# The last four heads of an attention block by way of values already multiplied by w_o (Trainium2, eight cores)

## The chip, the cores and the metric

The program runs on the 8 cores of one Trainium2 chip. Each core computes one element of the batch and sends nothing to another. The metric is the device time of the slowest core, in microseconds, smaller is better.

## The reference

One macaron block on x of shape (8, 256, 128); a core holds 256 rows of 128 features.

```python
x = x + 0.5 * ffn(layernorm(x))
x = x + attention(layernorm(x))
x = x + 0.5 * ffn(layernorm(x))
```

`ffn` expands 128 features to 512, applies a butterfly of 9 stages, gelu, a second butterfly and a contraction to 128. Its weights are the same in both places. The attention has 16 heads of 8 features, is causal, and adds the heads *before* the output projection, which all heads share:

```python
scores = where(causal, einsum("bhqd,bhkd->bhqk", Q, K) / sqrt(8), -1e5)
A = softmax(scores)
Z = einsum("bhqk,bhkd->bhqd", A, V)
out = einsum("bhsd,de->bse", Z, WO) + 16 * bO      # WO is 8 x 128
```

## The kernel before

The 256 rows are two halves `u` of 128 (0 and 1). The kernel runs in four stages: the butterflies are folded into two dense weights; the first feed-forward runs; the attention; the second feed-forward. Every engine has its own list of instructions written out in order, and semaphores tie them together. There is no planner: an instruction starts when it stands first on its engine and its waits are met. TensorE is filled with matmuls on constant data between stages (`warm`, 128x512 bf16).

Between the first feed-forward and the attention, `warm(8)` stands ahead of the transpose of the normalised half 0 (`transposed_x(1, 0)`), and ScalarE copies it to XNT. Keys and queries of half 0 follow (`keys(0)`, `queries(0)`), then the transpose of half 1, the second stack's keys and the values of half 0, `warm(2)`, and `keys(1)`, `queries(1)`. ScalarE writes each of them out with its bias (`high_k`, `high_q`), and VectorE writes what was rounded away (`low_k`, `low_q`). Keys are then masked by head into KM by VectorE, ScalarE, GpSimd and a DMA.

The attention walks over `UNITS`, which are (half of the queries, group of 4 heads), cut into 13 steps of at most 512 columns, here called step 0 to 12. Step i is made of

- `scores(i)` on TensorE (a mask matmul and two f32r matmuls), L1001 and L1004, into one of three banks;
- `maxima(i)` on VectorE, L765; `exps(i)` on ScalarE, L541, into PX;
- `transposed_p(i)` on TensorE, L1025, one transpose to a tile of 128 columns, two steps later;
- `copy_p(i)` to PT on VectorE (L773) or, for steps 1, 4, 7 and 10, on ScalarE (L549);
- and, where a unit ends, `pv(n)` three steps later (L1043), a copy of its result to OT, `transposed_o(n)` (L1072), and `zh(n)` on VectorE, which divides by the sums (L782, L785) into ZH.

The last group of half 1, heads 12 to 15, is split. Heads 12 and 13 (step 10) are a unit of their own and go the whole way through `pv`, OT and ZH. Heads 14 and 15 (steps 11 and 12) go by `pv_head` (L1055), a copy to OH on ScalarE (L561), and `projected_head` (L1064), and `add_head` (L793) adds each to the residual of half 1, scaled by its sum's reciprocal. All of ZH of a half is transposed (`transposed_z`, L1076), copied to ZT and multiplied by w_o (`projected_z`, L1083). VectorE adds that to the residual, which gives X[2] of half 0 (L721) and of half 1 (L846). Each half's statistics then go to GpSimd's power (L370), and the normalised rows to the transpose, the copy to XNT (half 0 by L445, half 1 by L851) and the up-projection L916 of the second feed-forward.

Values of all heads lie in VS with 32 columns to a head; the sum of a row of probabilities comes from a column of ones there, or, for heads 14 and 15, from the accumulator of the exponential.

PSUM has eight banks P0 to P7. In the attention P3, P4, P5 take the scores, P6 and P7 the transposes, and P0, P1, P2 what `pv` and `transposed_o` write.

Of the kernel before, what the change touches and what calls it, by code (L numbers as in the profile page):

```python
# [14 lines left out]
DH = D // H  # L15
# [28 lines left out]
LAST_HEADS = [r for i in LAST_STEPS for r in STEPS[i][1]]  # L44
Z_ROWS = (D, D - len(LAST_HEADS) * DH)
# [9 lines left out]
PT_ON_SCALAR = (1, 4, 7, 10)  # L55
PV_AFTER = 3
FOLD_AFTER = 5
OT_ON_VECTOR = LAST - 2
WARMUP = 11
WARM_LN = (8, 1, 2)  # L60
# [5 lines left out]
COLS = 40  # L66
# [54 lines left out]
def build(nc, x, tables, w_exp, w_con, w_qk, w_v, w_o, cols, rows, out):  # L121
    ctx = ExitStack()
    with ctx:
# [43 lines left out]
        WO = sb("WO", [128, 2, D])  # L167
# [22 lines left out]
        PX = sb("PX", [128, 2, 512])  # L190
# [5 lines left out]
        OH = sb("OH", [128, len(LAST_HEADS), 128])  # L196
# [9 lines left out]
        wv_in = sem("wv_in")  # L206
        wo_in = sem("wo_in")
# [66 lines left out]
        ot_dve = sem("ot_dve")  # L274
# [4 lines left out]
        zt_ready = sem("zt_ready")  # L279
# [3 lines left out]
        oh_ready = sem("oh_ready")  # L283
# [9 lines left out]
        FFN_UP = ((P[0], P[1], P[2], P[3]), (P[3], P[4], P[5], P[6]))  # L293
        FFN_DOWN = ((P[4], P[6]), (P[2], P[0]))

        XNT_BANK = (None, (P[5], P[5]), (P[2], P[1]))
        ZT_BANK = (P[2], P[1])
        WO_BANK = (P[2], P[1])

        OH_BANK = (P[5][:, 0:128], P[3][:, 0:128])  # L300
        HEAD_OUT = (P[5][:, 256:256 + D], P[3][:, 256:256 + D])

        K_AT = (P[1][:, 0:128], P[2][:, 0:128], P[7][:, 0:S])
        Q_AT = (P[0][:, 0:128], P[3][:, 0:128], P[0][:, 0:S])
# [6 lines left out]
        OT_BANK = (P[1], P[0], P[2])  # L311
# [4 lines left out]
        def _(sp):  # L316
# [7 lines left out]
            sp.dma_start(WO[:, :, :].rearrange("p n e -> p (n e)"), w_o).then_inc(wo_in, 16)  # L324
# [12 lines left out]
        def _(pool):  # L337
# [88 lines left out]
            for u in range(U):  # L426
                add_bias(1, u, BOH[:, :])

# [6 lines left out]
        def _(act):  # L435
# [86 lines left out]

            copy_xnt(1, 0)
# [10 lines left out]
            def exps(i):  # L534
                if i >= 2:
                    act.wait_ge(pt_done, i - 1)
                act.wait_ge(nm_ready, i + 1)
                heads = len(STEPS[i][1])
                keys = width(i) // heads
                for n in range(heads):  # L540
                    ins = act.activation(PX[:, i % 2, n * keys:(n + 1) * keys], S_BANK[i % 3][:, n * keys:(n + 1) * keys],  # L541
                                         ACT.Exp, bias=NM[:, i % 3, n:n + 1],
                                         accum_out=PSUMS[:, i - LAST_STEPS[0]:i - LAST_STEPS[0] + 1] if i in LAST_STEPS else None)
                ins.then_inc(exp_done, 1)

# [11 lines left out]
            def copy_head(k):  # L557

                rows = quadrant(LAST_HEADS[k])
                act.wait_ge(pv_done, LAST + k + 1)  # L560
                act.activation(OH[rows, k, :], OH_BANK[k][rows, :], ACT.Copy).then_inc(oh_ready, 1)  # L561

            for i in range(len(STEPS) + 1):
                if i < len(STEPS):
                    exps(i)
# [3 lines left out]
                if unit_ends(i - PV_AFTER) not in (None, OT_ON_VECTOR) and i < len(STEPS):  # L569
# [643 lines left out]
```

## Time and profile before

| | us |
|---|---|
| median of 3 runs | 55.4 (55.22 to 55.41) |
| the profiled execution | 55.19 |
| span of its slowest core (first to last instruction) | 53.6 |
| spans of all cores | 52.9 to 53.6 |
| TensorE busy in the span | 47.8 (89%) |
| ScalarE, VectorE, GpSimd busy | 37.0, 33.5, 25.6 |
| granted TensorE clock, mean of every core | 1.000 (the level of 2.4 GHz) |

The profile is that of one execution on the slowest core. Times count from the span's start; the execution's own time is 1.6 us more than the span. A group "PE" is a matmul, "PEld" the load of its weights, which can run while the matmul ahead is still at work. An f32 matmul shows as two rows of each, a transpose as one.

### The profile page before, as it was taken

Reading aid. Unit: us, or ns where it says so; the run is one execution under the profiler, and the core shown is the slowest. Engines: PE = TensorE matmul, PEld = TensorE weight load, DVE = VectorE, ACT = ScalarE, POOL = GpSimd, SP = SyncE. Lnnn points to the kernel's source line nnn. Section 1 sums busy time; section 2 is a strip of 40 time slices with the busy share of each in tenths; the row PEclk is TensorE's granted clock in tenths of the full one; section 3 lists DMA queues with packets and bytes.
Section 4 is the critical chain, followed back from the end, with each engine's and each line's share of the span. In section 5 each row is a group of like instructions: output and inputs, shape, how many; then the busy total and the mean of one; then the engine's idle time right before and its main releaser. Section 6 shows DMA issues by size and latency. Waiting matters only on the chain.

```text
span 53.6 us, 1458 instructions; the slowest of 8 cores (52.9 to 53.6 us)
## 1 busy us (share of the span) xinstructions
PE 47.8 (89%) x351; PEld 34.6 (64%) x354; DVE 33.5 (62%) x108; ACT 37.0 (69%) x108; POOL 25.6 (48%) x57
## 2 busy tenths in 40 slices
PE   1999987998999979897999999999999998699920
PEld 1333975897899347673667768767785665398910
DVE  0529956939905725599978963994999676522220
ACT  0829469798499128779989769988777877372800
POOL 3796199099794521999999960000000007160000
PEclk9999999999999999999999999999999999999999
DMA  0397969000000000000000000000000000000011
GB/s 0 61 292 85 277 165 272 27 0 6 0 6 18 0 0 0 0 0 0 6 12 12 12 6 12 0 0 0 0 0 12 6 0 0 0 0 6 0 49 49
DMA packets 1720, 1.87 MB, mean 35 GB/s; under 512 B 368, under 2 KB 1200, under 8 KB 1712
## 3 DMA queue, kind: packets, MB, share of 16 engines
q1 hardware_dynamic: 1568, 1.76, 13.4%
q8 instruction: 3, 0.05, 0.4%
q14 instruction: 5, 0.04, 0.3%
q10 hardware_dynamic: 144, 0.02, 0.2%
HBM read 1.58 MB, written 0.13 MB: 32 GB/s over the span
## 4 chain that ended last, share of the span: by engine, by line
PE 70%; ACT 9%; DVE 8%; issue 6%; POOL 1%; DVEq 0%; ACTq 0%; POOLq 0%
PE P L860 13%; PE P L1025 11%; PE P L1004 9%; PE P L925 7%; PE P L1043 7%; PE P L916 6%; PE P L1001 3%; PE P L904 3%; PE P L935 3%; ACT PX L541 2%; PE P L1072 2%; PE P L878 2%; DVE DN L672 1%; ACT KS L508 1%; DVE NM L765 1%
## 5 line engine op out<-in xcount | busy, mean ns | idle before, releaser
L541 ACT ACTIVATE PX<-P,NM 128x128 f32<-128x128 f32 (+1 forms) x32 | 11.3, 421 | 1.6 <-DVE NM L765 1.2
L765 DVE TENSOR_REDUCE NM<-P 128x2 f32<-128x512 f32 (+2 forms) x13 | 8.3, 645 | 2.8 <-PE P L1004 2.6
L421 POOL TENSOR_SCALAR KM<-KS,HM 128x128 fp32r<-128x128 f32 (+1 forms) x13 | 9.0, 718 | 2.1 <-DVE KS L735 2.1
L370 POOL TENSOR_TENSOR RS<-MV,HALF 128x1 f32<-128x1 f32 x4 | 2.2, 560 | 15.2 <-DVE MV L614 15.2
L860 PE MATMUL P<-const-bfloat16-1.0 128*128 128x512 bf16 x23 | 8.1, 500 | 1.2 <-PEq L1173 1.1
L1004 PE MATMUL P<-KM,QP 128*128 128x512 f32 (+1 forms) x26 | 9.1, 435 | 0.0
L1025 PE MATMUL P<-IDF,PX 128*128 128x128 f32 x48 | 7.5, 275 | 0.3 <-ACT PX L541 0.3
L1025 PEld LDWEIGHTS P<-IDF,PX 128*128 128x128 f32 x48 | 5.6, 140 | 2.5 <-issue 1.7
L493 ACT ACTIVATE HT<-P,BUP 128x128 f32<-128x128 f32 x16 | 4.8, 366 | 1.8 <-PE P L916 1.7
L860 PEld LDWEIGHTS P<-const-bfloat16-1.0 128*128 128x128 bf16 x25 | 2.9, 120 | 4.3 <-issue 3.5
L773 DVE COPY PT<-P 128x512 f32<-128x512 f32 (+1 forms) x9 | 5.5, 616 | 0.0
L916 PE MATMUL P<-XNT,WUP 128*128 128x128 f32 x32 | 4.5, 280 | 0.1
L925 PE MATMUL P<-WDN,HT 128*128 128x128 f32 x32 | 4.6, 282 | 0.0
L916 PEld LDWEIGHTS P<-XNT,WUP 128*128 128x128 f32 x32 | 4.0, 191 | 0.8 <-issue 0.8
L1004 PEld LDWEIGHTS P<-KM,QP 128*128 128x128 f32 x26 | 4.3, 194 | 0.2
L1043 PE MATMUL P<-PT,VS 128*32 128x128 f32 x88 | 4.3, 281 | 0.0
L925 PEld LDWEIGHTS P<-WDN,HT 128*128 128x128 f32 x32 | 4.1, 191 | 0.2
L1001 PE MATMUL P<-MSK,IDB 128*128 128x256 bf16 (+2 forms) x12 | 3.5, 295 | 0.2 <-ACT KM L521 0.2
L450 ACT ACTIVATE DIAG<-IDF,COL 128x128 f32<-128x128 f32 x8 | 2.6, 394 | 1.1 <-DMA COL<-cols 1.1
L549 ACT ACTIVATE PT<-P 128x512 f32<-128x512 f32 x4 | 2.4, 597 | 1.1 <-PE P L1025 1.0
L400 POOL TENSOR_SCALAR PARTD<-DN,COL 128x128 f32<-128x128 f32 x4 | 2.5, 632 | 1.4 <-DVE DN L672 1.4
L1043 PEld LDWEIGHTS P<-PT,VS 128*32 128x32 f32 x88 | 2.1, 108 | 1.3 <-issue 1.3
(116 smaller groups left out, 87.5 us busy)
## 6 DMA issues: line engine op xcount, KB each, us to landing
WEXP<-w_exp SPq DMA_DIRECT2D x1, 258.0 KB, 3.3
WCON<-w_con SPq DMA_DIRECT2D x1, 256.0 KB, 6.0
WQK<-w_qk SPq DMA_DIRECT2D x1, 256.0 KB, 6.2
ROW<-rows SPq DMA_DIRECT2D x1, 256.0 KB, 6.1
TAB<-tables SPq DMA_DIRECT2D x1, 176.0 KB, 2.8
X<-x SPq DMA_DIRECT2D x1, 128.0 KB, 4.5
WO<-w_o SPq DMA_DIRECT2D x1, 128.0 KB, 6.0
KM<-KS SPq DMA_DIRECT2D x8, 8.0 KB
```

The costliest lines, as they stand in the source:

```text
L421: pool.tensor_scalar(KM[:, h, at], KS[:, h // HPS, at], HM[:, h % HPS:h % HPS + 1], None, ALU.mult).then_inc(km_pool, 1)
L493: act.activation(HT[:, c, u * 128:(u + 1) * 128], FFN_UP[n][k][:, 0:128], ACT.Gelu, bias=BUP[:, c:c + 1])\
L541: ins = act.activation(PX[:, i % 2, n * keys:(n + 1) * keys], S_BANK[i % 3][:, n * keys:(n + 1) * keys], ACT.Exp, bias=NM[:, i % 3, n:n + ...
L765: dve.tensor_reduce(NM[:, i % 3, 0:n], S_BANK[i % 3][:, 0:width(i)].rearrange("p (n k) -> p n k", n=n), AX.X, ALU.max, negate=True).then_i ...
L773: dve.tensor_copy(PT[:, i % PT_BUFS, 0:width(i) // 128, :], PT_BANK[i % 2][:, 0:width(i)].rearrange("p (n q) -> p n q", q=128)).then_inc(p ...
L860: pe.matmul(bank[:, :], ONES[:, 0:128], ONES, start=True, stop=True)
L916: pe.matmul(FFN_UP[n][k][:, 0:128], WUP[:, c * 128:(c + 1) * 128], XNT[:, u * 128:(u + 1) * 128], start=True, stop=True).then_inc(up_done, 1)
L925: ins = pe.matmul(FFN_DOWN[n][u][:, 0:D], HT[:, c, u * 128:(u + 1) * 128], WDN[:, c, :], start=k == 0, stop=k == C - 1)
L1001: pe.matmul(by_tile[:, 1::2, :] if u else by_tile, IDB[:, :], MSK[:, 0:len(heads), :], start=True, stop=False, skip_group_check=True)
L1004: ins = pe.matmul(ps[:, 0:width(i)], QP[:, a, part, u * 128:(u + 1) * 128], KM[:, HPG * g + heads.start:HPG * g + heads.stop, 0:(u + 1) * ...
L1025: ins = pe.transpose(PT_BANK[i % 2][:, n * 128:(n + 1) * 128], PX[:, i % 2, n * 128:(n + 1) * 128], IDF[:, :])
L1043: ins = pe.matmul(OT_BANK[n % 3][quadrant(r), 0:128], VS[:, keys, HPG * g + r, :], PT[:, i % PT_BUFS, (r - heads.start) * (u + 1) + keys, ...
```

## The change

Since all heads share w_o, the product of a head's probabilities with V and then with w_o is the product with V w_o, which can be made ahead. The change does so for heads 12 to 15 of half 1.

- **Ahead of the attention.** `heads_through_wo` multiplies w_v of each of the four heads (loaded as WVT, 8 x 512, by a DMA of its own) by w_o: four f32 matmuls 128x128 at the place of two of the eight warm-ups. ScalarE copies the 128x512 result to WVO. `values_through_wo(0)` multiplies the normalised rows of half 0 by WVO, one f32 matmul 128x512, at the place of `warm(2)`; `values_through_wo(1)` does so for half 1, in the loop behind `scores(2)`. VectorE copies both to VW, at steps 4 and 5 (`copy_vw`, 128x512 each).
- **The last four heads.** Step 10 leaves the unit path. Each head is now PT times VW straight into 128 columns of PSUM (`out_of_head`, two f32 matmuls 128x128). Heads 12 and 15 are added with their reciprocal sums by `add_head`. Heads 13 and 14 are scaled earlier: their probabilities are transposed by an ordinary f32 matmul with a diagonal of the reciprocal sums, which GpSimd makes (DG), so that their outputs and the projection of ZH of half 1 add up in one PSUM region. The values' bias for these heads comes from 32 rows of ZT that GpSimd fills early.
- **Engines and order in the tail.** Steps 10, 11 and 12 are all copied to PT by ScalarE, behind the copy of ZT of half 0; ScalarE no longer copies OH; VectorE copies ZT of half 1. The exponentials of step 10 now write accumulators too. The copy of OT that VectorE made goes to ScalarE. The unit of heads 12 and 13 (its `pv`, OT copy, `transposed_o`, `zh`) is gone. `scores(12)` stands ahead of the transposes of step 10. PX has 3 buffers in place of 2.
- **Banks and waits.** `pv(n)` cycles through P0, P2, P1 in place of P1, P0, P2. `values_through_wo` writes P2 and P1. So `pv(1)` and `pv(2)` wait for the two `copy_vw`, and `pv(0)` waits for `low_q(2)`, whose source is P0 (before, `pv(1)` did). `keys(1)`, `queries(1)` and `queries(2)` wait for the low parts before them.
- **Second feed-forward.** The transpose of half 1 stands ahead of the first down-projection instead of behind it.

```diff
-UNITS = [(0, 0), (1, 0), (0, 1), (1, 1), (0, 2), (0, 3), (1, 2), (1, 3), (1, 3)]
+UNITS = [(0, 0), (1, 0), (0, 1), (1, 1), (0, 2), (0, 3), (1, 2), (1, 3)]
-PT_ON_SCALAR = (1, 4, 7, 10)
+PT_ON_SCALAR = (1, 4, 7, 10, 11, 12)
-WARM_LN = (8, 1, 2)
+WARM_LN = (6, 1)
-        OT_BANK = (P[1], P[0], P[2])
+        OT_BANK = (P[0], P[2], P[1])
...
+            pool.tensor_scalar(ZT[:, 128:S], IDF[:, :], 0.0, COL[:, COL_BV:COL_BV + 1], ALU.mult, ALU.add).then_inc(bv_ready, 1)
...
+            for k, head in enumerate(SCALED):
+                pool.wait_ge(rh_ready, k + 1)
+                pool.tensor_scalar(DG[:, k, :], IDF[:, :], RH[:, head:head + 1], None, ALU.mult).then_inc(dg_ready, 1)
...
+            act.wait_ge(wvo_done, 1)
+            act.activation(WVO[:, :, :].rearrange("p n e -> p (n e)"), WVO_BANK[:, :], ACT.Copy).then_inc(wvo_ready, 1)
...
+            def copy_vw(u):
+
+                dve.wait_ge(vw_done, u + 1)
+                dve.tensor_copy(VW[:, u, :, :].rearrange("p n e -> p (n e)"), VW_BANK[u][:, :]).then_inc(vw_ready, 1)
+
+            def sums_inverted(i):
+
+                heads = slice(STEPS[i][1].start, STEPS[i][1].stop)
+                dve.wait_ge(exp_done, i + 1)
+                dve.reciprocal(RH[:, heads], PSUMS[:, heads]).then_inc(rh_ready, 1)
...
+            def heads_through_wo():
+
+                pe.wait_ge(wo_in, 16)
+                pe.wait_ge(wvt_in, 16)
+                for n in range(len(LAST_HEADS)):
+                    ins = pe.matmul(WVO_BANK[:, n * D:(n + 1) * D], WVT[:, n, :], WO[0:DH, :], start=True, stop=True)
+                ins.then_inc(wvo_done, 1)
+
+            def values_through_wo(u):
+
+                pe.matmul(VW_BANK[u][:, :], XNT[:, u * 128:(u + 1) * 128], WVO[:, :, :].rearrange("p n e -> p (n e)"),
+                          start=True, stop=True).then_inc(vw_done, 1)
...
+            def scaled_tile(i, n, bank):
+
+                at = slice(n * 128, (n + 1) * 128)
+                k = SCALED.index(STEPS[i][1].start + n // U)
+                return pe.matmul(bank[:, at], PX[:, i % 3, at], DG[:, k, :], start=True, stop=True, skip_group_check=True)
...
-                elif n == 1:
                     pe.wait_ge(q_low, 3)
+                else:
+                    pe.wait_ge(vw_ready, n)
...
+            def out_of_head(i, n, bank, start, stop):
+
+                r = STEPS[i][1].start + n
                 for keys in range(U):
+                    ins = pe.matmul(bank, PT[:, i % PT_BUFS, n * U + keys, :], VW[:, keys, LAST_HEADS.index(r), :],
+                                    start=start and keys == 0, stop=stop and keys == U - 1, skip_group_check=True)
+                return ins
```

On TensorE, between the first feed-forward and step 0, the list before read as follows (L860 is a warm-up, L871 the transpose of a half, L954, L958, L962 and L965 keys, queries, second keys and values):

```order
L925 MATMUL P<-WDN,HT 128x128 x8
L860 MATMUL P<-const-bfloat16-1.0 128x512 x8
L871 MATMUL P<-IDF,XN 128x128
L860 MATMUL P<-const-bfloat16-1.0 128x512
L954 MATMUL P<-XNT,WQK 128x128
L958 MATMUL P<-XNT,WQS 128x128
L871 MATMUL P<-IDF,XN 128x128
L962 MATMUL P<-XNT,WQK 128x128
L965 MATMUL P<-WV,XNT 128x128
L860 MATMUL P<-const-bfloat16-1.0 128x512 x2
L954 MATMUL P<-XNT,WQK 128x128
```

and of the changed kernel (L870 the warm-up, L881 the transpose, L979 `heads_through_wo`, L984 `values_through_wo`):

```order
L935 MATMUL P<-WDN,HT 128x128 x8
L979 MATMUL P<-WO,WVT 128x128 x4
L870 MATMUL P<-const-bfloat16-1.0 128x512 x6
L881 MATMUL P<-IDF,XN 128x128
L870 MATMUL P<-const-bfloat16-1.0 128x512
L964 MATMUL P<-XNT,WQK 128x128
L968 MATMUL P<-XNT,WQS 128x128
L881 MATMUL P<-IDF,XN 128x128
L972 MATMUL P<-XNT,WQK 128x128
L988 MATMUL P<-WV,XNT 128x128
L984 MATMUL P<-WVO,XNT 128x512
L964 MATMUL P<-XNT,WQK 128x128
```

Four matmuls came in for two warm-ups ahead of the first transpose, and one f32 matmul of 512 columns for two warm-ups ahead of `keys(1)`.

On VectorE, from `low_q(2)` to the maxima of step 6 the changed kernel has these (L756 `low_q`, L779 `maxima`, L787 `copy_p`, L805 `copy_vw`, L796 and L799 `zh`; with what each waits for):

```order
L756 SCALAR_TENSOR_TENSOR QP<-P,BQS,QP 128x256 [waits q_high]
L779 TENSOR_REDUCE NM<-P 128x4 [waits s_done]
L779 TENSOR_REDUCE NM<-P 128x2 [waits s_done]
L787 COPY PT<-P 128x512 [waits pt_done]
L805 COPY VW<-P 128x512 [waits vw_done]
L779 TENSOR_REDUCE NM<-P 128x2 [waits s_done]
L796 RECIPROCAL RL<-P 128x4 [waits ott_done]
L787 COPY PT<-P 128x512 [waits pt_done]
L799 TENSOR_TENSOR ZH<-P,RL 128x32 [waits rl_ready]
L805 COPY VW<-P 128x512 [waits vw_done]
```

The two L805 rows are new; the maxima of steps 5 and 6 stand right behind them, and the rest keeps its order.

On TensorE, the tail of the list before, from the `pv` of heads 8 to 11 on (L1043 `pv`, L1055 `pv_head`, L1064 `projected_head`, L1076 `transposed_z`, L1083 `projected_z`):

```order
L1043 MATMUL P<-PT,VS 32x128 x8
L1025 MATMUL P<-IDF,PX 128x128 x2
L1043 MATMUL P<-PT,VS 32x128 x4
L1076 MATMUL P<-IDF,ZH 128x128
L1025 MATMUL P<-IDF,PX 128x128 x2
L1072 MATMUL P<-IDF,OT 128x128
L1072 MATMUL P<-IDF,OT 128x64
L1055 MATMUL P<-PT,VS 32x128 x2
L1083 MATMUL P<-WO,ZT 128x128
L1055 MATMUL P<-PT,VS 32x128 x2
L1076 MATMUL P<-IDF,ZH 112x128
L1064 MATMUL P<-WO,OH 128x128 x2
```

and now (L1082 `pv`, L1064 the scaled transposes, L1058 the plain ones, L1091 `out_of_head`, L1102 `transposed_z`, L1145 and L1155 the projections of ZT):

```order
L1082 MATMUL P<-PT,VS 32x128 x8
L1064 MATMUL P<-DG,PX 128x128 x2
L1102 MATMUL P<-IDF,ZH 128x128
L1064 MATMUL P<-DG,PX 128x128 x2
L1058 MATMUL P<-IDF,PX 128x128 x2
L1098 MATMUL P<-IDF,OT 128x128
L1145 MATMUL P<-WO,ZT 128x128
L1091 MATMUL P<-VW,PT 128x128 x4
L1102 MATMUL P<-IDF,ZH 96x128
L1091 MATMUL P<-VW,PT 128x128 x4
L1155 MATMUL P<-WO,ZT 128x128
```

The eight small matmuls with VS for heads 12 to 15 and the two projections of a head made room for eight matmuls of 128 columns with VW, and four transposes became matmuls with DG.

## Rows read from the trace of the kernel before

**Rows 1.** The chain that ended last, by time: start us, us, what.
```profile
14.61 0.89 PE P L916 x8
...
19.03 0.13 PE P L871
...
21.75 0.35 ACT KS L508
...
25.30 0.63 PE P L1025 x4
...
28.25 0.44 PE P L1025 x4
...
41.07 0.56 PE P L1043 x8
...
42.98 0.43 PE P L1083 x2
```

**Rows 2.** The timeline ahead of step 1: start, us, engine, work [idle before].
```profile
17.01 1.52 PEld L860 LDWEIGHTS P<-const-bfloat16-1.0 128*128 128x128 bf16 x8
...
18.36 0.34 DVE L618 TENSOR_SCALAR XN<-X,MV,RS 128x128 f32<-128x128 f32 x1
...
20.74 0.28 ACT L445 ACTIVATE XNT<-P 128x128 f32<-128x128 f32 x1
...
21.18 0.44 PE L954 MATMUL P<-XNT,WQK 128*128 128x128 f32 x2
...
23.21 0.60 PE L958 MATMUL P<-XNT,WQS 128*128 128x256 f32 x2
...
23.64 0.27 PE L1001 MATMUL P<-MSK,IDB 128*128 128x256 bf16 x1
```

**Rows 3.** The timeline of steps 2 to 6.
```profile
24.27 0.71 PE L1004 MATMUL P<-KM,QP 128*128 128x512 f32 x2
...
26.04 0.69 DVE L773 COPY PT<-P 128x512 f32<-128x512 f32 x1
...
26.76 0.48 DVE L742 SCALAR_TENSOR_TENSOR QP<-P,BQS,QP 128x256 fp32r<-128x256 f32 x1
27.14 0.16 PEld L1043 LDWEIGHTS P<-PT,VS 128*32 128x32 f32 x8 [0.17 <-issue]
...
28.36 0.69 DVE L765 TENSOR_REDUCE NM<-P 128x2 f32<-128x512 f32 x1 [0.51 <-PE P L1004]
...
29.89 0.38 PEld L1043 LDWEIGHTS P<-PT,VS 128*32 128x32 f32 x16 [0.17 <-issue]
...
30.25 0.66 DVE L773 COPY PT<-P 128x512 f32<-128x512 f32 x1
...
31.44 0.69 DVE L765 TENSOR_REDUCE NM<-P 128x4 f32<-128x512 f32 x1 [0.43 <-PE P L1004]
31.70 0.16 PEld L1043 LDWEIGHTS P<-PT,VS 128*32 128x32 f32 x8 [0.17 <-issue]
```

**Rows 4.** TensorE from 40.1 to 45.4 us by line and shape: busy us, mean ns.
```profile
L1055 PE MATMUL P<-PT,VS 128*32 128x128 f32 x8 | 1.2, 275 | 0.0
...
L1064 PE MATMUL P<-WO,OH 32*128 32x128 f32 x4 | 0.8, 314 | 0.0
```

**Rows 5.** GpSimd over the whole span by line and shape.
```profile
L421 POOL TENSOR_SCALAR KM<-KS,HM 128x128 fp32r<-128x128 f32 x9 | 5.4, 622 | 2.1 <-DVE KS L735 2.1
```

**Rows 6.** The timeline of the tail.
```profile
41.09 0.19 ACT L541 ACTIVATION_READ_ACCUMULATOR PX<-P,NM 128x1 f32 x1
...
42.02 1.28 ACT L574 ACT_TABLE_LOAD   x1
...
44.58 0.40 ACT L580 ACTIVATE NX<-X,MV 128x128 f32<-128x128 f32 x1
...
45.63 0.29 DVE L846 TENSOR_TENSOR X<-XB,P 128x128 f32<-128x128 f32 x1
...
48.89 0.91 PE L916 MATMUL P<-XNT,WUP 128*128 128x128 f32 x6
```

More of the change, by code:

```diff
@@ L118, in quadrant, with build @@
     return slice(QUAD * r, QUAD * (r + 1))
-def build(nc, x, tables, w_exp, w_con, w_qk, w_v, w_o, cols, rows, out):
+def build(nc, x, tables, w_exp, w_con, w_qk, w_v, w_vt, w_o, cols, rows, out):
     ctx = ExitStack()
@@ L825, in _ @@
                     low_q(2)
[L826 to L834 removed]
+                if i in (4, 5):
+                    copy_vw(i - 4)
+            sums_inverted(LAST_STEPS[2])
             zh(LAST - 1)
@@ L1097, in _ @@
                     pv(unit_ends(i - PV_AFTER))
-            before, last = LAST_STEPS
-            transposed_p(before)
+            two, third, fourth = LAST_STEPS
+            scores(fourth)
+            transposed_o(LAST - 2)
+            wait_pt(two - 2)
+            pe.wait_ge(exp_done, two + 1)
+            for n in range(U):
+                transposed_tile(two, n, PT_BANK[two % 2])
             pv(LAST - 1)
+            pe.wait_ge(dg_ready, 1)
+            for n in range(U, 2 * U):
+                ins = scaled_tile(two, n, PT_BANK[two % 2])
+            ins.then_inc(pt_done, 1)
             transposed_z(0)
-            transposed_p(last)
-            transposed_o(LAST - 2)
-            transposed_o(LAST - 1)
-            pv_head(before)
-            projected_z(0)
-            pv_head(last)
-            transposed_z(1)
-            projected_head(before)
-            projected_head(last)
-            projected_z(1)
+            pe.wait_ge(exp_done, third + 1)
+            pe.wait_ge(dg_ready, 2)
+            for n in range(U):
+                ins = scaled_tile(third, n, PT_BANK[third % 2])
+            ins.then_inc(pt_done, 1)
+            pe.wait_ge(exp_done, fourth + 1)
+            for n in range(U):
+                ins = transposed_tile(fourth, n, LAST_PT_BANK)
+            ins.then_inc(pt_done, 1)
+            transposed_o(LAST - 1)
+            pe.wait_ge(zt_act, 1)
+            pe.matmul(WO_BANK[0], ZT[:, 0:128], WO[:, :], start=True, stop=True).then_inc(wo_done, 1)
+            pe.wait_ge(pt_act, pt_copies(two, True))
+            out_of_head(two, 0, FIRST_OUT, True, True).then_inc(head_done, 1)
+            out_of_head(two, 1, WO_BANK[1], True, False)
+            transposed_z(1)
+            pe.wait_ge(pt_act, pt_copies(third, True))
+            out_of_head(third, 0, WO_BANK[1], False, False)
+            pe.wait_ge(pt_act, pt_copies(fourth, True))
+            out_of_head(fourth, 0, LAST_OUT, True, True).then_inc(head_done, 1)
+            pe.wait_ge(zt_dve, 1)
+            pe.matmul(WO_BANK[1], ZT[:, 128:S], WO[:, :], start=False, stop=True, skip_group_check=True).then_inc(wo_done, 1)
             warm(WARM_END[0], P[7])
```

189 lines of the change are left out of this document (87 added, 102 removed).

## The prediction, made before the changed kernel ran

> **What bounds the kernel now.** I read the chain that ended last first. From 25.30 us, the transposes of step 0, to 43.4 it is TensorE without one piece of another engine [rows 1]: in the attention every TensorE microsecond counts, and so does every wait put in front of it. Ahead of 25.3 the chain hops: the transpose of half 0 behind the warm-ups (19.03), the write-out of K of half 1 by ScalarE at 21.75, masks, maxima, exponentials of step 0. After 43.4 it hops again, through both halves' statistics. Then I read the timeline at each place where the change puts work, to see what slack is there. So the questions are: does the preparation fit into gaps, and does the tail get shorter by more than what does not fit?
>
> **Unit prices.** Eight rows of f32 matmul take 0.89 us in the chain [rows 1], so one f32 matmul of 128 columns (two rows) costs 0.22. Four transposes take 0.44, one 0.11 [rows 1]. An f32 matmul of 256 columns starts at 23.21 and the next matmul at 23.64 [rows 2]: 0.43, so 512 columns cost 0.86. Eight warm-up loads span 1.52 [rows 2], 0.21 each.
>
> **Ahead of step 0.** The normalised half 0 is ready at 18.36 + 0.34 = 18.70 [rows 2]. The eight warm-ups begin at about 17.12 and end at 17.12 + 8 x 0.214 = 18.83; the transpose ends at 19.16 (0.13 of it behind them in the chain) [rows 1], so it starts at about 18.87: engine and data meet almost exactly. Now 4 x 0.22 + 6 x 0.214 = 2.17 stands there in place of 1.71, so the transpose moves by 0.46, less the 0.04 to 0.08 it waited: **+0.40**. The stationary side has only 8 rows, and no row of 8 is in the trace; the nearest, 32 rows deep, take 0.8 for four rows of matmul [rows 4], no less than full ones. So I take nothing off; the bound below is that the four cost nothing, which would make this term -0.04.
>
> Then XNT of half 1 was ready at 20.74 + 0.28 = 21.02 and `keys(1)` started at 21.18 [rows 2], so the two warm-ups in front had about 0.15 to spare. Now 0.86 stands there for 0.43: +0.40 + 0.43 - 0.15 = **+0.69** for `keys(1)`. ScalarE writes K of half 1 at 21.75 with hardly any wait ahead (its masks end just then, by the chain) [rows 1], and from there the chain leads through the low parts, the masks of half 1 and the maxima of step 0, which stand behind them on VectorE. Steps 0 to 2 thus start 0.69 late; step 0's scores could start 0.4 late, but nothing uses that. The copy to WVO on ScalarE (about 0.6, as any 128x512 copy) falls in its wait for the transpose.
>
> **Steps 2 to 6, counted on top of the 0.69.** `scores(2)` start at 24.27 [rows 3]. By columns, two matmuls of 512 take 0.43, and the engine is free at about 24.8. `values_through_wo(1)` occupies it to 25.66, and the transposes of step 0 start then and not at 25.30: +0.36. Part of that is made up, since step 1's transposes waited for their exponentials. But `pv(0)` must now wait for `low_q(2)`, the source of which is its bank. VectorE copied step 0's P at 26.04 and did `low_q(2)` from 26.76 to 27.24 [rows 3]. With transposes 0.36 later it ends at 27.59, and the first weights of `pv(0)` load at 27.69 instead of 27.14 [rows 3]: **+0.55**. Scores 4 and 5 are behind it.
>
> VectorE's two copies of 128x512 cost about 0.60 each, start to start; it waited 0.51 ahead of the maxima of step 4 [rows 3]. In their new place the maxima of step 4 run from 28.9 to 29.6, the copy of P follows to 30.2, the first `copy_vw` to 30.78. `pv(1)` loads its weights at 29.89 before [rows 3]; now it waits for that copy, as it writes the same bank: 30.88, +1.00 in all. The second copy stands behind the maxima of step 5 and the copy of P that was at 30.25 [rows 3], and ends at 32.76; `pv(2)`, at 31.70 before [rows 3], loads at 32.86: **+1.16** in all, of which 0.61 is the two copies. The idle 0.43 ahead of step 6's maxima [rows 3] takes the rest on VectorE. Behind that the loop is TensorE without a gap again (it is so in the chain), so nothing gives the delay back: the last steps start 0.69 + 1.16 = **1.85** late. Prices at the ends: if the copies and the waits hide wholly, 0.69 + 0.36; if nothing hides, 0.89 + 0.86 + 1.20 + 0.5.
>
> The third PX buffer frees exponentials from waiting for old transposes, but the chain has none in this stretch. GpSimd's fill of ZT (0.62 by its nearest row [rows 5]) stands in an idle stretch ahead of the statistics; nobody waits.
>
> **The tail.** Removed on TensorE: `pv` of heads 12 and 13, 0.56 [rows 1], two `pv_head` with 1.2 together and two projections of a head with 0.44 by unit price [rows 4], one short transpose: about 2.2. Added: eight matmuls of 0.22 = 1.76, and four tiles transposed by an f32 matmul instead of a transpose, 4 x 0.11 = 0.44: 2.2. TensorE's work in the tail is the same. A diagonal product was not in the trace; two rows instead of one is what its plain f32 neighbours show, at least 0 and at most 0.22 more a tile.
>
> The Trainium skill (TensorE: Matmul & The Clock Gate, Terms, the entry xbus) says that the transpose mode is four times as fast for fp32 than without. By that the four scaled tiles would cost 0.44 each, and the tail 0.88 more than by the rows, which show a factor of two. That is a rival below.
>
> What is left is the order. Walking it through: the exponentials of step 10 now read two accumulators (0.19 each [rows 6], overlapping), so ScalarE and the reciprocal are some 0.25 later, `pv(6)` 0.3 later. The diagonal takes GpSimd 0.62 [rows 5] behind each reciprocal, just in time. Step 12's P is copied at about 43.2 (in the clock of before), the last head's product ends 44.6, the projection of ZT 45.0. ScalarE's load of the gelu table, at 42.02 before for 1.28 [rows 6], now starts at 43.2, and with the dummy behind it ends at 44.7, just as half 0's statistics call ScalarE, which was 44.58 [rows 6]. X[2] of half 1 is written at 45.4 instead of 45.63 [rows 6]: -0.22; half 0's statistics come 0.2 later, because the ZT copy and one `add_head` stand in front of them. In the second feed-forward the up-projections of half 1, at 48.89 before [rows 6], wait for half 1's transpose (which gains another 0.06 by its new place) and for the down-projections of half 0, which are 0.2 later: they start at 48.74. **-0.15.** The ends: -0.9 if the last head's chain (one TensorE stage and one copy less) is all that counts, +0.4 if half 0 is.
>
> **The sum.** 0.69 + 0.55 + 0.61 - 0.15 = +1.70. Made against the profiled execution's own 55.19 that gives 56.9; the median of the runs, 55.4, lies 0.2 above that execution, and I keep 56.9.
>
> **Rivals.**
> *The waits hide.* VectorE catches up in its gaps (0.51, 0.43), and `pv(1)` and `pv(2)` hardly wait; only TensorE's own added work is left: 0.69 + 0.36 - 0.15 = +0.9, 56.1. For it: VectorE is busy only 62% of the span. Against: both copies are put where its own chain to `pv` is tight.
> *Faster.* The tail is decided by the last head, whose way from its exponentials (41.09 + 0.19 = 41.28 [rows 6]) to X[2] at 45.63 took 4.35; a `pv_head` of 0.6 and a copy of 0.27 with its handovers leave it: -0.95. It decides once what the preparation adds stays under 0.95; with the front alone at 0.69 the kernel gives 54.9. Against: TensorE has no less to do there.
> *No change.* The same with 0.9 to 1.1 of preparation: 55.2 to 55.5.
> *The diagonals are dear*, by the page's factor: 56.9 + 0.9 = 57.8.
>
> **How the numbers follow.** The walk as it stands 0.55 (its own range 56.4 to 57.5), waits hidden 0.20, dear diagonals 0.10, faster 0.10, no change 0.05. 0.5% (0.28 us) is about what a measurement of this kernel can tell from no change. So faster 0.10, same 0.05, slower 0.85. The range for 8 in 10 takes the second case whole and the dear case to its price: 55.8 to 57.8.
>
> **What the new profile should show.** The transpose of half 0 starts at about 19.3, `keys(1)` at 21.9; step 0's transposes at 26.3; `pv(0)` waits for VectorE's QP write, `pv(1)` and `pv(2)` for its VW copies; the last scores start about 1.85 later than before; from there to the up-projections of half 1 it takes a little less time than before. I am wrong at the first place if the transpose of half 0 stays at 18.9; in the middle if scores 6 start less than 1.4 late; in the tail if from the last scores to X[2] of half 1 more than 0.6 us is gained.

## The result, and the profile of the changed kernel

The changed kernel took 58.32 us (median of 6 runs, 58.25 to 58.81), the kernel before 55.36 on the same chip (55.22 to 55.41). The ratio is 1.0555, with a 95% interval of 1.0527 to 1.0582: 2.96 us slower. The forecast had the direction right and the size too small: 56.9 was predicted, and 58.32 lies above the range's end of 57.8.

The page of the changed kernel, busy time by engine. Its slowest core has a span of 56.7 us, 3.1 more than before.

```profile
PE 49.6 (87%) x361; PEld 36.4 (64%) x361; DVE 33.6 (59%) x107; ACT 37.6 (66%) x111; POOL 27.1 (48%) x60
```

The granted clock of TensorE is 1.000, the level of 2.4 GHz, on seven cores and 0.996 on the eighth, so the clock has no part in this.

The chain that ended last in the changed kernel (start us, us, what), up to step 0:

```profile
15.61 1.79 PE P L935 x16
17.40 1.08 PE P L979 x8
18.48 1.41 PE P L870 x6
19.89 0.12 PE P L881
20.10 0.29 ACT XNT L463
20.39 0.14 issue
20.52 0.46 PE P L964 x2
...
21.76 0.86 PE P L984 x2
22.62 0.22 PE P L964 x2
...
26.17 0.86 PE P L984 x2
27.02 0.44 PE P L1058 x4
```

This answers to [rows 1] and [rows 2]. L979, the products of W_V and w_o, and six warm-ups (L870) take 2.49 us of the chain ahead of the transpose of half 0 (L881). A piece of the chain starts where the one ahead ends, so starts are read from the timeline:

```profile
17.33 1.15 PE L979 MATMUL P<-WO,WVT 8*128 8x128 f32 x8
...
18.41 1.48 PE L870 MATMUL P<-const-bfloat16-1.0 128*128 128x512 bf16 x6
...
19.73 0.27 PE L881 MATMUL P<-IDF,XN 128*128 128x128 f32 x1
```

Further down the chain, both `values_through_wo` (L984) are themselves links of the chain, 0.86 us each, with TensorE's next work directly behind.

The same chain, steps 2 to 5:

```profile
28.29 0.49 DVE QP L756
28.78 0.24 issue
29.02 0.43 PE P L1082 x8
...
30.84 0.35 DVE PT L787
31.20 0.24 issue
31.44 0.69 DVE VW L805
32.13 0.35 issue
32.48 0.64 PE P L1082 x16
```

Before, TensorE alone made the chain from 25.30 to 43.4 [rows 1]. Now VectorE is in it twice, at the two places forecast: `low_q(2)` (L756) ahead of `pv(0)`, and the first `copy_vw` (L805) ahead of `pv(1)`. The 0.24 and 0.35 called issue are the way from VectorE's write to TensorE's first matmul. The chain leaves TensorE once more, ahead of the transposes of step 10 (L1058), which wait for the maxima of that step (L779) and for exponentials with accumulators (L562):

```profile
40.17 0.70 DVE NM L779
...
42.42 0.20 ACT PX L562
...
42.67 0.41 PE P L1058 x2
```

Counted from the start of scores 12, the `pv` behind them, that of heads 8 to 11, starts 0.32 later than before (1.31 against 1.00).

The list of waits of the changed kernel names both waits of `pv` (who waits for whom: us in total, times, longest):

```profile
PE P L1082 <- DVE VW L805: 0.8, 1, 0.8
...
PE P L1082 <- DVE QP L756: 0.4, 1, 0.4
```

And the timeline of the tail of the changed kernel (start us, us, engine, work, in brackets the idle time before it and its releaser), which answers to [rows 6]:

```profile
46.93 0.29 DVE L846 COPY ZT<-P 96x128 f32<-96x128 f32 x1 [0.28 <-PE P L1102]
47.17 0.35 DVE L816 SCALAR_TENSOR_TENSOR XB<-P,RH,XB 128x128 f32<-128x128 f32 x1
47.44 0.18 DVE L628 BATCH_NORM_AGGREGATE MV<-ST 128x2 f32<-128x9 f32 x1
...
49.85 1.13 PE L926 MATMUL P<-XNT,WUP 128*128 128x128 f32 x8
...
50.70 1.14 ACT L511 ACTIVATE HT<-P,BUP 128x128 f32<-128x128 f32 x4 [0.99 <-PE P L926]
...
52.03 0.83 PE L926 MATMUL P<-XNT,WUP 128*128 128x128 f32 x6
```

Half 0's statistics (L628) stand behind the copy of ZT and an `add_head`, and the copy of ZT itself waits 0.28 for a transpose on TensorE. The gelu (L511) begins 0.85 behind the first up-projection (L926).

To see where the 2.96 arose I read eight places in the timeline of each core and took the median of the eight cores. The clock here starts at the end of the first feed-forward's last down-projection, which both kernels reach at 17.09. Numbers are us.

| place | before | after | later by | forecast |
|---|---|---|---|---|
| transpose of half 0 | 1.58 | 2.34 | +0.75 | +0.40 |
| `keys(1)` | 3.89 | 5.06 | +1.17 | +0.69 |
| first transposes of P | 8.02 | 9.45 | +1.43 | +1.05 |
| `pv(0)` | 9.85 | 11.61 | +1.77 | +1.24 |
| `pv(1)` | 12.60 | 15.07 | +2.47 | +1.69 |
| scores of step 12 | 21.77 | 24.40 | +2.63 | +1.85 |
| X[2] of half 1 | 28.34 | 30.81 | +2.46 | +1.63 |
| last output | 34.13 | 37.08 | +2.95 | +1.70 |

Differences are taken before rounding.

### The profile page after: what moved, and what is told of

Same layout as the page of the kernel before. It is cut to its first block, busy times and chain, and to the rows that moved or that the text cites. A ratio compares the mean times of both kernels' runs of the same rounds, so it can differ in the third digit from the quotient of the medians.

```text
span 56.7 us, 1481 instructions; the slowest of 8 cores (55.8 to 56.7 us)
## 1 busy us (share of the span) xinstructions
PE 49.6 (87%) x361; PEld 36.4 (64%) x361; DVE 33.6 (59%) x107; ACT 37.6 (66%) x111; POOL 27.1 (48%) x60
## 4 chain that ended last, share of the span: by engine, by line
PE 71%; issue 8%; DVE 8%; ACT 6%; POOL 1%; DVEq 1%; ACTq 0%; POOLq 0%
PE P L870 12%; PE P L1031 8%; PE P L935 7%; PE P L1082 5%; PE P L926 5%; PE P L1058 5%; PE P L1028 4%; PE P L984 3%; PE P L914 3%; PE P L945 3%; PE P L1064 2%; PE P L968 2%; DVE NM L779 2%; PE P L979 2%; ACT PX L562 2%
## 5 line engine op out<-in xcount | busy, mean ns | idle before, releaser
L562 ACT ACTIVATE PX<-P,NM 128x128 f32<-128x128 f32 (+1 forms) x32 | 11.4, 421 | 3.5 <-DVE NM L779 3.5
L779 DVE TENSOR_REDUCE NM<-P 128x2 f32<-128x512 f32 (+2 forms) x13 | 8.3, 644 | 2.8 <-PE P L1031 2.7
L870 PE MATMUL P<-const-bfloat16-1.0 128*128 128x512 bf16 x21 | 7.6, 511 | 1.1 <-PEq L1214 1.1
L1058 PE MATMUL P<-IDF,PX 128*128 128x128 f32 x44 | 6.8, 273 | 0.1
L1058 PEld LDWEIGHTS P<-IDF,PX 128*128 128x128 f32 x44 | 5.4, 140 | 1.9 <-issue 0.8
L445 POOL TENSOR_SCALAR DG<-IDF,RH 128x128 f32<-128x128 f32 x2 | 1.2, 603 | 10.4 <-DVE RH L811 10.4
L511 ACT ACTIVATE HT<-P,BUP 128x128 f32<-128x128 f32 x16 | 4.7, 367 | 1.8 <-PE P L926 1.7
L870 PEld LDWEIGHTS P<-const-bfloat16-1.0 128*128 128x128 bf16 x21 | 2.4, 123 | 4.2 <-issue 3.5
L787 DVE COPY PT<-P 128x512 f32<-128x512 f32 x7 | 4.7, 672 | 0.2 <-PE P L1058 0.2
L1082 PE MATMUL P<-PT,VS 128*32 128x128 f32 x80 | 3.6, 279 | 1.4 <-DVE VW L805 0.8
L926 PE MATMUL P<-XNT,WUP 128*128 128x128 f32 x32 | 4.5, 277 | 0.1
L926 PEld LDWEIGHTS P<-XNT,WUP 128*128 128x128 f32 x32 | 4.0, 192 | 0.6 <-issue 0.6
L571 ACT ACTIVATE PT<-P 128x512 f32<-128x512 f32 (+1 forms) x6 | 2.9, 530 | 1.1 <-PE P L1058 1.1
L1082 PEld LDWEIGHTS P<-PT,VS 128*32 128x32 f32 x80 | 1.9, 108 | 2.7 <-issue 2.7
```

The lines of the kernel that those rows point to most:

```text
L511: act.activation(HT[:, c, u * 128:(u + 1) * 128], FFN_UP[n][k][:, 0:128], ACT.Gelu, bias=BUP[:, c:c + 1])\
L562: ins = act.activation(PX[:, i % 3, n * keys:(n + 1) * keys], S_BANK[i % 3][:, n * keys:(n + 1) * keys], ACT.Exp, bias=NM[:, i % 3, n:n + ...
L779: dve.tensor_reduce(NM[:, i % 3, 0:n], S_BANK[i % 3][:, 0:width(i)].rearrange("p (n k) -> p n k", n=n), AX.X, ALU.max, negate=True).then_i ...
L787: dve.tensor_copy(PT[:, i % PT_BUFS, 0:width(i) // 128, :], PT_BANK[i % 2][:, 0:width(i)].rearrange("p (n q) -> p n q", q=128)).then_inc(p ...
L870: pe.matmul(bank[:, :], ONES[:, 0:128], ONES, start=True, stop=True)
L926: pe.matmul(FFN_UP[n][k][:, 0:128], WUP[:, c * 128:(c + 1) * 128], XNT[:, u * 128:(u + 1) * 128], start=True, stop=True).then_inc(up_done, 1)
```

## The experiments

Two theories stood. **A**, the walk of the prediction: preparation and waits are paid on one path, each at its own place, so each place can be mended alone and the savings add up. **B**, its rivals: the loss comes from something else, such as dear diagonals, or from waits that would move elsewhere once one is taken away. "Profile" below is the change of the last output in the table's clock, against 37.08. Whole runs also hold the start-up ahead of that clock's zero, which in the profiled executions lies between 16.7 and 17.2, so their medians move by some tenths for reasons that have nothing to do with the edit. Small differences are therefore read from the profile.

**a, the preparation left out.**

```diff
-            act.wait_ge(wvo_done, 1)
-            act.activation(WVO[:, :, :]..., WVO_BANK[:, :], ACT.Copy).then_inc(wvo_ready, 1)
...
+            dve.memset(VW[:, :, :, :], 0.0).then_inc(vw_ready, 1)
...
-                if i in (4, 5):
-                    copy_vw(i - 4)
...
-            heads_through_wo()
-            warm(WARM_LN[0])
+            warm(8)
...
-            values_through_wo(0)
+            warm(2)
...
-                if i == 2:
-                    values_through_wo(1)
...
+            pe.wait_ge(wo_in, 16)
+            pe.wait_ge(wvt_in, 16)
...
+            pe.wait_ge(vw_ready, 1)
```

> The changed kernel without its preparation: w_v w_o, its copy and both products with the values are left out, VW is filled with zeros early (so heads 12 to 15 add nothing), and the warm-ups of before (8 and 2) stand in their places. The tail and its order stay. Theory (the preparation is the loss, by steps: 0.75 ahead of the first transpose, 0.43 ahead of keys(1), 0.28 and 0.86 in steps 2 to 6): 2.3 of the 2.96 us come back, 55.9 to 56.1. Rival (the tail is dear by itself): over 57.

Measured: 56.81 us, ratio 1.0298 (1.0242 to 1.0355). The expectation missed by 0.7, and the experiment added costs of its own. The transpose of half 0 was 0.23 late, at 1.81; the fill of VW, which VectorE does ahead of it, is the likely cause. From scores 12 to the last output it took 13.06 where the changed kernel takes 12.69: in the tail VectorE stood still for 0.47 ahead of a write of ZH, where j has about 0.1, and TensorE 0.27 ahead of the products of the last heads, where the added waits stand. Why VectorE stood still is open; ZH waits for VectorE's own reciprocal only. The run could not price what it was made for, so j repeats it.

**b, four warm-ups fewer.** They have no result that the kernel uses.

```diff
-WARM_LN = (6, 1)
+WARM_LN = (2, 1)
```

> Two warm-ups instead of six behind the four small matmuls. Theory: the transpose of half 0 starts where its data is ready, at 18.95 instead of 19.73, and all behind it moves: 0.75 us less, 57.6. Rival (something later absorbs it, or the clock falls without the warm-ups): less than 0.3.

Measured: 57.4 us, ratio 1.0387 (1.0341 to 1.0433); profile -0.76. The chain of b at that place:

```profile
17.38 1.08 PE P L979 x8
18.46 0.54 PE P L870 x2
19.00 0.25 PE P L881
```

The transpose starts at 1.56, 0.03 earlier than before the change, and all of its 0.78 but 0.02 reaches the end of the kernel. `keys(1)` is still 0.42 late (4.31): the 512 columns of L984 (0.86) against two warm-ups (0.43), with nothing subtracted.

**c, the two copies of VW earlier on VectorE:** the first between the masks of K and `low_k(1)`, the second in step 3.

```diff
             ...
+            copy_vw(0)
             ...
-                if i in (4, 5):
-                    copy_vw(i - 4)
+                if i == 3:
+                    copy_vw(1)
```

> The same two copies to VW on VectorE, but the first between the masks of half 0 and low_k(1), where the engine sat idle 0.89 us, and the second behind the maxima of step 3, where it sat idle 0.86. Theory (pv(1) and pv(2) wait for the copies): 0.86 less, 57.45. Rival (the delay at pv is TensorE's own added work or bank traffic): less than 0.3.

Measured: 57.32 us, ratio 1.0365 (1.0327 to 1.0402); profile -0.96. The chain of c at `pv(1)` (L1083) has no VectorE:

```profile
31.02 0.44 PE P L1059 x4
...
31.56 0.63 PE P L1083 x16
```

From `pv(0)` to `pv(1)` it takes 2.65, less than the 2.75 before the change; in the changed kernel it was 3.46. So `pv(1)` pays nothing for the copies if they stand in VectorE's idle time.

**d, c and other banks.** `pv(0)` starts in P2, which the early copy has freed, and `pv(1)` in P0, the bank of `low_q(2)`, one step later. The waits move with them, and so do the banks of the tail.

```diff
-        FFN_DOWN = ((P[4], P[6]), (P[1], P[0]))
+        FFN_DOWN = ((P[4], P[6]), (P[1], P[2]))
...
-        OT_BANK = (P[0], P[2], P[1])
+        OT_BANK = (P[2], P[0], P[1])
```

> As the one before, and P0 and P2 change places in what pv and the tail write, so that pv(0) no longer waits for low_q(2). Theory: another 0.3 less, 57.1. Rival (the wait only moves to the transposes behind it): the same as the one before.

Measured: 56.95 us, ratio 1.0304 (1.0267 to 1.0341). From the first transposes of P to `pv(0)` it takes 1.65 (2.16 in c, 1.83 before the change). The chain of d runs from transposes to `pv(0)` (L1085) directly:

```profile
28.07 0.44 PE P L1059 x4
28.50 0.35 PE P L1085 x8
```

Against c the profile shows -0.26: of 0.52 won at `pv(0)`, half is left at `pv(1)`, which by the chain follows the transposes and no longer VectorE.

**e and g, two theories of the tail.** In the changed kernel the gelu of half 0 starts 0.85 behind the first up-projection, before it started 0.56 behind. e gives half 1's up-projections the banks they had; g puts the transpose of half 1 back behind the first down-projection.

```diff
-        FFN_UP = ((P[0], P[1], P[2], P[3]), (P[5], P[6], P[7], P[4]))
+        FFN_UP = ((P[0], P[1], P[2], P[3]), (P[3], P[4], P[5], P[6]))
```

```diff
+            down(1, 0, 0)
             transposed_x(2, 1)
-            down(1, 0, 0)
```

> The four up-projections of half 0 write the banks that they wrote before (P3, P4, P5, P6 in place of P5, P6, P7, P4). After the change the first gelu started 0.85 us behind the first of these matmuls, before 0.56. Theory A (the place in PSUM does it): 0.56 again, and 0.2 to 0.3 us less, 58.05. Theory B (the order on TensorE or the place in ScalarE's program does it): no difference.

> The transpose of half 1 stands behind the first down-projection again, as before the change. Theory B for the late gelu (the order on TensorE): the gelu starts 0.56 behind, and 0.2 less. Otherwise the same within 0.1, as half 0's chain decides here.

Measured: e 58.51 us, ratio 1.0573 (1.0537 to 1.0609), profile 0.00; g 58.91 us, ratio 1.0655 (1.0599 to 1.0711), profile +0.36. In both the gelu is still 0.84 to 0.85 behind, so neither banks nor order cause that. The miss in g is of use: the new order is worth 0.36, where I had given it 0.06.

**i, one instruction more on ScalarE,** a one-column exponential into a buffer of its own, ahead of the copy of WVO.

```diff
+            act.activation(EXTRA[:, :], HALF[:, 0:1], ACT.Exp)
             act.wait_ge(wvo_done, 1)
             act.activation(WVO[:, :, :]..., WVO_BANK[:, :], ACT.Copy).then_inc(wvo_ready, 1)
```

> The changed kernel with one more instruction in ScalarE's program, an exponential of one column ahead of the copy to WVO, where the engine is idle. The first gelu of half 0 starts 0.85 us behind its matmul in every version of the changed kernel, 0.56 before; without the copy to WVO (one instruction less) the pause came between two gelus instead. Theory (a pause of 0.28 us tied to a place in ScalarE's program): it moves one instruction earlier, into the wait for the matmul, and 0.2 to 0.3 us come back. Rival (the pause belongs to the data or the banks): no change.

Measured: 57.97 us, ratio 1.0457 (1.0420 to 1.0493); profile -0.29. The timeline of i in its second feed-forward:

```profile
50.19 1.13 PE L928 MATMUL P<-XNT,WUP 128*128 128x128 f32 x8
50.75 1.14 ACT L512 ACTIVATE HT<-P,BUP 128x128 f32<-128x128 f32 x4 [0.70 <-PE P L928]
```

The gelu is 0.56 behind again. A kernel with one instruction more is 0.3 us faster: ScalarE pauses for 0.28 to 0.29 us at a place that depends on how many instructions stand ahead of it in its program. Counting ScalarE's records in the traces, the place is the same in every kernel here, ahead of record 188: in the changed kernel that is the first gelu of half 0, in a and j the second, in l the copy to XNT. In i and in the kernel before record 188 is a wait for a semaphore, and the pause is hidden but for 0.1 at most.

**f, half 0's statistics first:** `aggregate(2, 0)` right behind its moments on VectorE, ahead of the copy of ZT and `add_head`.

```diff
+            aggregate(2, 0)
             ...
-            aggregate(2, 0)
```

> VectorE aggregates the statistics of half 0 right behind its moments, ahead of the copy of ZT and the first add_head. Theory (half 0's chain decides the tail; it came 0.4 late because two instructions stand in front of it): 0.3 to 0.5 less, up to where half 1's transpose takes over (0.56), 57.9. Rival (half 1's chain decides): same.

Measured: 57.71 us, ratio 1.0433 (1.0366 to 1.0500); profile -0.57. From scores 12 to the statistics it takes 4.95 where the changed kernel takes 5.64 and the kernel before 5.23. Then half 1 ends last, as the chain of f shows; it goes through X[2] of half 1 (L856) and its statistics:

```profile
48.09 0.30 DVE X L856
...
48.88 0.21 DVE MV L628
```

**h, plain transposes for the two heads that are scaled through a diagonal.** The heads 13 and 14 stay unscaled, and GpSimd's diagonals with the waits for them are left out too.

```diff
-                return pe.matmul(bank[:, at], PX[:, i % 3, at], DG[:, k, :], start=True, stop=True, skip_group_check=True)
+                return pe.transpose(bank[:, at], PX[:, i % 3, at], IDF[:, :])
```

> The four tiles of heads 13 and 14 are transposed by the plain transpose, without the diagonal, without GpSimd's two multiplications and without the waits on them; their heads come out unscaled. My theory (a scaled tile costs two rows of 0.11 for one): 0.44 on TensorE and at most 0.2 of waits, 0.3 to 0.6 less, 57.9. Rival (dear diagonals, by the factor of four): 0.9 or more less, 57.4.

Measured: 58.09 us, ratio 1.0502 (1.0455 to 1.0549); profile -0.25, a little under the expected 0.3 to 0.6. The chain of the changed kernel and that of h at the same two places (L1064, L1061 are the tiles, two of them in each line):

```profile
43.76 0.64 PE P L1064 x4
44.40 0.11 PE P L1102
44.51 0.56 PE P L1064 x4
```

```profile
43.69 0.37 PE P L1061 x2
44.06 0.16 PE P L1099
44.22 0.23 PE P L1061 x2
```

Two scaled tiles take 0.56 to 0.64 against 0.23 to 0.37 in the chain. From start to start in the timeline it is 0.51 to 0.55 against 0.26 to 0.30, so 0.12 to 0.13 more a tile, close to the 0.11 of two rows for one. The Trainium skill's factor of four (TensorE: Matmul & The Clock Gate, Terms, xbus) would make 0.33 more. By it a tile would have taken 0.44; it took 0.26 to 0.32, and the rival "dear diagonals" with its 0.9 falls. From the first to the last of the four tiles it takes 1.31 in the changed kernel (43.76 to 45.07) and 0.76 in h (43.69 to 44.45), 0.55 less; 0.30 of that is lost again behind them. Part of the loss is a wait that the tiles had hidden: TensorE starts the matmuls of the last heads 0.30 behind the projection of ZT in h, 0.18 in the changed kernel.

**j, a again, without what disturbed it:** no fill of VW, the waits for the weights ahead of the warm-ups, where they cost nothing, and a constant buffer in the place of VW.

```diff
             ...
+            pe.wait_ge(wo_in, 16)
+            pe.wait_ge(wvt_in, 16)
             warm(8)
             ...
-                    ins = pe.matmul(bank, PT[...], VW[:, keys, LAST_HEADS.index(r), :],
+                    ins = pe.matmul(bank, PT[...], WCON[:, LAST_HEADS.index(r), :],
```

> As the first version without preparation, but without its early fill of VW (the products of the last heads read the contraction weights as a stand-in) and without its extra waits in the tail: those stand ahead of the warm-ups. Left out again: w_v w_o, its copy, both products with the values, the copies to VW. Theory: 0.3 for pv(0)'s wait and 0.35 in the tail stay, 55.9 to 56.1. Rival (the tail itself costs 0.7 or more, as in the first version): 56.4 or more.

Measured: 56.08 us, ratio 1.0119 (1.0082 to 1.0156); profile -2.15. Without the preparation, and so without the outputs of heads 12 to 15, 2.15 of the 2.95 come back. The transpose of half 0 is where it was before the change (1.58), and `keys(1)` within 0.1 (3.98). What is left is 0.80. Some 0.15 of it is neither tail nor bank: on six of the eight cores VectorE's second mask of half 1 starts 0.38 behind the first instead of 0.19, and these cores end at 34.92 to 34.94, the other two at 34.78. What that pause is stays open; a and l show it on most of their cores, the kernel before and the changed kernel on none. The rest is the change of the tail, of the banks and of the waits for low parts. The bank can be seen in the timeline of j, where no work was added and `pv(0)` (L1076) waits for `low_q(2)` (L754) all the same:

```profile
27.20 0.48 DVE L754 SCALAR_TENSOR_TENSOR QP<-P,BQS,QP 128x256 fp32r<-128x256 f32 x1
...
27.94 0.42 PE L1076 MATMUL P<-PT,VS 128*32 128x128 f32 x8 [0.29 <-DVE QP L754]
```

From the first transposes to `pv(0)` it takes 2.19 there and 1.83 before. The tail of j, from scores 12 on, takes 12.64 against 12.36.

**k, b, c, d and f together.** Its edit is the sum of theirs.

> Together: two warm-ups, both copies to VW early, P0 and P2 changed, half 0's statistics first. Theory (each cost by itself, in a row on one path): 0.8 + 1.0 + 0.4 + 0.6 less, 55.5 to 55.8. Rival (they overlap): over 56.2.

Measured: 55.76 us (8 runs), ratio 1.0059 (1.0036 to 1.0082); profile -2.54. In the profile b gives 0.76 singly, d (with c) 1.22 and f 0.57, together 2.56. The mends add up to within 0.02, as theory A has it: these are separate costs on one path. By the medians the single gains make 2.90 and k shows 2.56; the start-up, which differs between these versions (in the profiled executions d's is 0.4 shorter than that of the changed kernel), is large enough for that gap.

**l, k with the products of VW in halves** of 256 columns, spread over four places, one part copied by ScalarE, and with VectorE's and ScalarE's order in steps 10 to 12 changed so that copies of P precede reciprocals and ZT.

```diff
-            def values_through_wo(u):
+            def values_through_wo(u, half):
...
+                at = slice(2 * D * half, 2 * D * (half + 1))
...
-                if i == 2:
-                    values_through_wo(1)
+                if i in (2, 3):
+                    values_through_wo(1, i - 2)
```

> As k_mended, and each product of the values in two matmuls of 256 columns, put where TensorE waited (half 0: in the place of two warm-ups and behind queries(1), its second part copied by ScalarE; half 1: behind scores 2 and 3); and in the tail VectorE copies step 9's P ahead of the reciprocal of step 10 and takes step 11's reciprocal ahead of the maxima of step 12, ScalarE copies step 10's P ahead of ZT. Theory: 0.4 from the front, 0.2 from the tail, 55.0 to 55.3, at or just below the kernel before. Rival (TensorE's added work has no room): same as k_mended.

Measured: 55.5 us (10 runs), ratio 1.0022 (1.0000 to 1.0044). The expectation of 55.0 to 55.3 was just missed. `keys(1)` is only 0.09 later than before the change. The chain of l shows most of why scores 12 are still 0.43 late: the halves (L996) are there in full, 0.43 each, for a 512-column product in two pieces takes as long as in one.

```profile
25.31 0.43 PE P L996 x2
25.74 0.44 PE P L1073 x4
...
26.86 0.43 PE P L996 x2
27.29 0.44 PE P L1073 x4
```

Some 0.15 is VectorE's pause of j: the one core of l without it ends at 34.30, the others at 34.42 to 34.45. The tail is 0.13 shorter than before the change (12.23 against 12.36; in k, where it takes 12.11, by 0.26). That does not show a gain in the idea itself, for the new order of half 1's transpose alone is worth 0.36 (g), and the kernel before was not tried with it. No version here beats the kernel before; l equals it at best.

The places again, for the experiments that the text compares (clock and median as above, us):

| kernel | transpose of half 0 | `keys(1)` | `pv(0)` | `pv(1)` | scores 12 | last output |
|---|---|---|---|---|---|---|
| before | 1.58 | 3.89 | 9.85 | 12.60 | 21.77 | 34.13 |
| after | 2.34 | 5.06 | 11.61 | 15.07 | 24.40 | 37.08 |
| b | 1.56 | 4.31 | 10.86 | 14.32 | 23.65 | 36.32 |
| c | 2.34 | 5.06 | 11.63 | 14.29 | 23.45 | 36.12 |
| d | 2.34 | 5.06 | 11.12 | 14.03 | 23.19 | 35.86 |
| j | 1.58 | 3.98 | 10.49 | 13.14 | 22.29 | 34.93 |
| k | 1.56 | 4.31 | 10.37 | 13.28 | 22.43 | 34.54 |
| l | 1.56 | 3.98 | 10.40 | 13.04 | 22.20 | 34.43 |

## Why the prediction was right in direction and wrong in size

The forecast was +1.70, and +2.95 came in the profile (+2.96 in the medians). Up to the last scores the mechanism is the forecast one at each place, as b, c, d and k show, and its prices were too low; in the tail the sign was wrong as well. Four terms were off, and all on the same side: 0.48 + 0.04 + 0.25 + 0.47 = 1.24 of the 1.25.

**Ahead of step 0: +0.69 forecast, +1.17 measured.** Two parts. First, "the four cost 0.22 each". The eight rows of L979 do start 0.11 apart, but around them 0.1 is lost three times: the first starts 0.21 behind the last row of the down-projection, the second 0.21 behind the first, and the first warm-up 0.20 behind the last. That makes 0.29 more than the 0.89 reckoned. The two added waits are not the reason, for in j they stand at the same place and the transpose is not late; what it is at the border to the 8-row weights wasn't tried. The six warm-ups were reckoned rightly: 1.32 from 18.41 to 19.73, 0.22 each. Second, the slacks I took off. I subtracted 0.06 at the transpose and 0.15 at `keys(1)`, because XNT was written at 21.02 and `keys(1)` started at 21.18 [rows 2]. But the chain of the changed kernel shows that this 0.14 is what the way from ScalarE's write to TensorE takes wherever TensorE waits for it (20.39, "0.14 issue"); the warm-ups in front ended together with it, and there was no slack to spend. b confirms it: the transpose could start 0.03 earlier and no more, and `keys(1)` is late by 0.42.

**`pv(0)` on top: +0.55 forecast, +0.59 measured.** Right in place and size. That the cause is the bank and the order around `low_q(2)`, and not only TensorE's own 0.36, is shown by j (the wait without the product) and by d (the bank changed, 0.52 back at this place).

**The two copies: +0.61 forecast, +0.86 measured.** The place was right: `pv(1)` waits for the first copy, `pv(2)` starts 0.16 later still, as forecast. What failed is the handover: I let `pv(1)` load its weights 0.10 behind the copy's end, and the load came 0.32 behind it, the first matmul 0.35 (chain, 32.13). c takes the wait away and wins 0.81 there.

**Nothing given back until the last scores: right.** +2.63 at `pv(2)` and +2.63 at scores 12.

**The tail: -0.15 forecast, +0.32 measured.** X[2] of half 1 does come earlier, by 0.16 (0.22 forecast), and that of half 0 by 0.29. The failed step is "half 0's statistics come 0.2 later": they come 0.40 later, counted from scores 12 (5.64 against 5.23, rounded), and everything behind them takes this over. I had counted the two instructions in front of them and not that the copy of ZT waits 0.28 for its transpose, which TensorE does behind four matmuls of the last heads. The up-projections of half 1, which I had 0.15 earlier, come 0.39 later, behind half 0's gelu with ScalarE's pause of 0.29, which no row of the kernel before showed; the new order, worth 0.36 by g, does little more than make up for that pause. f and i each take one of the two away. The price of the diagonals was nearly right: 0.12 to 0.13 more a tile against the plain transpose, 0.11 taken. h puts the whole at 0.25, waits for GpSimd's diagonals included. One reading behind "TensorE's work in the tail is the same" was uneven: the 1.2 of the two `pv_head` is busy time with the end of each matmul in it, and their eight rows start 0.11 apart, which makes 0.88, while the added matmuls were priced from start to start. TensorE had some 0.3 more to do than reckoned.

**The rivals.** "The waits hide" fell: VectorE's gaps of 0.51 and 0.43 did not take the copies where they stood. They would have held, one step earlier, by c. "Faster" fell: even with the preparation gone (j) the tail was 0.28 longer. The last head's way did get shorter, though by 0.16 and not by 0.95; what decided was half 0's statistics. The Trainium skill's factor of four (TensorE: Matmul & The Clock Gate, Terms, xbus) was not seen: from start to start a scaled tile took 0.26 to 0.28, a plain one 0.13 to 0.15, a factor of about 2.

**Of the signs named ahead,** all but the last pointed the right way. In the clock of the page before, the transpose of half 0 came at 19.6 (19.3 named), `keys(1)` at 22.3 (21.9), step 0's transposes at 26.7 (26.3), and the waits for QP and VW are there. Scores 12 were 2.6 late, not 1.85. From there to the up-projections of half 1 it took 0.39 more, not a little less. None of the three signs of being wrong came.

The range failed in the same way as the sum: its upper end added only the 0.9 of the dear diagonals to the likeliest case, though the text had itself worked out that full prices give 0.89 + 0.86 + 1.20 + 0.5. Where an added piece stands on a chain without a gap, those full prices belong into the range.

## What to carry to other kernels

When one engine is the chain without a gap, its added work is paid in full, and each new wait on another engine adds the handover: take this from the "issue" lines of the chain, which here are 0.14 to 0.35 us, before calling any interval a slack. Put a new copy where its engine idles and the product that it needs is already there (c: 0.96 us for moving two calls), and give the bank that is read last to the latest user (d). When work is taken out of a tail, count by engine what replaces it, and ask which of the halves ends last: here the change shortened the way to X[2] of both halves, but put two instructions and a wait ahead of half 0's statistics, which were binding.

## What the runs showed of the hardware

- **A pause on ScalarE that moves with its program.** The gelu of half 0 started 0.85 instead of 0.56 us behind the first up-projection; other banks (e) and another order on TensorE (g) left it so, one instruction more ahead (i) removed it, at a gain of 0.29 us. In a and j, with fewer instructions ahead, the pause lies between the gelus: four take 1.39 us instead of 1.14, as the timeline of j has it:

```profile
48.35 1.39 ACT L511 ACTIVATE HT<-P,BUP 128x128 f32<-128x128 f32 x4 [0.70 <-PE P L922]
```

  What it is stays open; no run here tells. A difference of 0.3 us between two versions of this kernel can be this alone.
- **Few rows of weights are no cheaper.** The rows of matmuls with 8-row weights start 0.11 us apart, as those with 128 rows do, and 0.1 more is lost three times around the group of eight.
- **A pause on VectorE.** Between two masks of half 1, 0.19 us on six cores of j, seven of l and five of a; 0.15 of it reaches the last output. Its cause is open.
- **A 512-column f32 product** took 0.86 us in one piece and 2 x 0.43 in two.
- **Handovers to TensorE:** 0.14 us behind ScalarE's write of XNT, 0.24 behind VectorE's 128x256 write of QP, 0.35 behind its 128x512 copy of VW. It isn't the engine alone: behind VectorE's write of DN it is 0.14 too (chain of the changed kernel, 13.14). Whether it's the size, the reading of PSUM or the kind of matmul that makes the difference wasn't tried.
